# Rotary rows made three times by the projection, two batches spread by DMA, and new engine orders in a fused attention and expert layer

### What does this kernel compute?

```python
c_kv = x @ W_kv_down                                  # x: 32 x 256 x 128
k_rope = rotary(c_kv @ W_k_rope); q_rope = rotary(x @ W_q_rope)      # 32 wide
k, v, q = heads(c_kv @ W_k_up), heads(c_kv @ W_v_up), heads(x @ W_q) # 16 heads of 8
scores = (q . k + q_rope . k_rope) / sqrt(8 + 32), causal
x = layernorm(x + softmax(scores) @ v @ W_o)
probs = softmax(x @ Wg); topv, topi = top_k(probs, 2); topv /= sum(topv)
h = gelu(x @ Wu[e]); y = h @ Wd[e]                    # 8 experts, 128 -> 256 -> 128
x = layernorm(x + gelu(x @ W1) @ W2 + sum_e gate[e] * y[e])
```

### Which lines change?

Each of the two rotary weights is laid out three times (and three times with its halves swapped), so that the projection writes all three strips of 32 rows; q and k have a projection and a bank each. The rows are then rounded where they lie, and the strips that hold LO are overwritten in place (low_rope): there is no DMA between. Batches 0 and 1 are spread over the heads by VectorE, batches 2 and 3 by DMA (spread_by_dma). The three rows of a head part are interleaved by stride 3. The maxima are split behind the transposition (low_max), and HI and LO go to the stack by a DMA each. Wide weights, tokens and ones are loaded from ScalarE's queue. Norms are applied by ScalarE as x * rstd + shift, the shift made by VectorE; the gates come from one tanh. All orders are new: steps of up and down of batches 0 and 1 stand among the attention of later batches.

```diff
+LOW_ROPE = [slice(2 * DR, 3 * DR), slice(0, DR)]
-ATTN_WIDTHS = [D, D, D, 2 * DR, 2 * DR, D, D, NE]
+ATTN_WIDTHS = [D, D, D, 2 * ROPE_ROWS, 2 * ROPE_ROWS, D, D, NE]
 PE_ORDER:
-    ... score_group:3:5@6 score_group:3:6@4 values_step:2:5 score_group:3:7@2 router:0:0@5 up:0:0@0 ...
+    ... max_group:2:10@0 max_group:2:11@5 up:0:0@4 router:0:0@1 values_step:1:5 values_step:1:6 up:0:1@3
+    values_step:1:7 up:0:2@2 transpose_max:2:0@1 up:0:3@0 down:0:0@4 up:0:4@5 transpose_av:1:0@3 ...
 ACT_ORDER:
+    ... exp_group:1:11 gelu:0:0 gelu:0:1 up_scaled:0:2 gap_tangent:0:0 copy_max:2:0 copy_av:1:0 gelu:0:2
+    gelu:0:3 gelu:0:4 gelu:0:5 place_values:2:0 load_down:0:1 copy_attnT:1:0 exp_group:2:0 ...
 SP_ORDER:
-    load_wide:0:0 stack_rope:0:0 stack_heads:0:0 stack_rope:0:1 stack_heads:0:1 load_wide:0:1 ...
+    stack_heads:0:0 stack_heads:0:1 stack_heads:1:0 stack_max:0:0 stack_heads:1:1 stack_heads:2:0 stack_max:0:1
+    stack_heads:2:1 spread_by_dma:2:0 stack_max:1:0 spread_by_dma:2:1 stack_heads:3:0 stack_heads:3:1
+    spread_by_dma:3:0 stack_max:2:0 spread_by_dma:3:1 stack_max:3:0 store:0:0 ...
-            def stack_rope(n, part):
...
-                    engine.dma_start(rope_rows[at:at + rows, n % 2, side, :], roped[part][first:first + rows, n % 2]
-                                     ).then_inc(st_rope[n][part], 16)
+            def sum_rope(n, j):
+                engine.tensor_tensor(rope_sum[:, :, :], rope_products[:, :, 0, :], rope_products[:, :, 1, :], ALU.add)
+            def round_rope(n, j):
+                copy(rope_rows[:, n % 2, :, :], rope_sum[:, :, :])
+            def low_rope(n, side):
+                rows = LOW_ROPE[side]
+                here = rope_rows[rows, n % 2, side, :]
+                engine.tensor_tensor(here, rope_sum[rows, side, :], here, ALU.subtract)
+            def spread_by_dma(n, half):
+                heads = NH // SPREADS
+                row = rope_rows[:, n % 2].rearrange("p s t -> p (s t)")
+                engine.dma_start(stacks[0:ROPE_ROWS, n % ST_BUFS, half * heads:(half + 1) * heads].rearrange(
+                        "p h s t -> p h (s t)"),
+                    row.unsqueeze(1).to_broadcast([ROPE_ROWS, heads, 2 * T])).then_inc(st_spread[n][half], 16)
-                rows = [slice(at, at + HD) for at in range(ROPE_ROWS, MAX_ROWS, HD)]
+                rows = [slice(ROPE_ROWS + g, MAX_ROWS, 3) for g in range(3)]
+            def stack_max(n, j):
+                for part, made_by in [(HI, "copy_max"), (LO, "low_max")]:
+                    engine.wait_ge(*done(made_by, n, j))
+                    engine.dma_start(stacks[MAX_ROWS + part:MAX_ROWS + part + 1, n % ST_BUFS, maxima(n, j), 0, :],
+                                     max_rows[0:heads, n, j, part, :]).then_inc(st_max[n][j], 16)
             def project_rope(n, side):
+                of = [xT, ckvT][side]
                 for swapped in range(2):
-                    for j, (a, b) in enumerate([(HI, HI), (HI, LO), (LO, HI)]):
-                        for strip, (w, of) in enumerate([(wqr, xT), (wqr, xT), (wkr, ckvT), (wkr, ckvT)]):
...
+                    w = [part[:, swapped * ROPE_ROWS:(swapped + 1) * ROPE_ROWS] for part in (wqr, wkr)[side]]
+                    mm = three(bank[0:ROPE_ROWS, swapped * T:(swapped + 1) * T], w, of_batch(of, n))
+            def normed(norm, n, done_step):        # ScalarE, in place of VectorE's subtract and multiply
+                for t in range(NT):
+                    act.activation(tokens[:, n, t, :], tokens[:, n, t, :], ACT.Identity,
+                                   bias=shift[norm][:, n, t:t + 1], scale=rstd[norm][:, n, t:t + 1])
-                act.activation(gap_exp[:, n, :], gap[:, n, :], ACT.Exp, scale=UNSCALE)
+                act.activation(gap_tanh[:, n, :], gap[:, n, :], ACT.Tanh, scale=0.5 * UNSCALE)
```

More of the change, by code:

```diff
@@ L205, in steps_of, with signals_of, counted @@
     return found
+def signals_of(step, n, e):
+    return (1 if e == 0 else NT) if step == "add_expert" else SIGNALS.get(step, 1)
+def counted(name, order):
+    before, found = {}, {}
+    for step, n, j, _ in steps_of(order):
+        at = before.get(step, 0)
+        found[step, n, j] = (f"{name}_{step}", at)
+        before[step] = at + signals_of(step, n, j)
+    return found
 def run(order, steps):
-    for step, n, j, _ in steps_of(order):
+    for step, n, j, bank in steps_of(order):
         steps[step](n, j)
-def wait(engine, semaphore, value):
-    if value > 0:
-        engine.wait_ge(semaphore, value)
-def av_of_group(g):
-    return next(s for s, groups in enumerate(STEP_GROUPS) if g in groups)
 def build_layer(nc, x, x_turned, w_attn, w_up, w_down, tables, ones_rows, out):
@@ L288, in build_layer @@
         rstd = [sb(f"rstd{norm}", [P, NB, NT]) for norm in range(2)]
+        shift = [sb(f"shift{norm}", [P, NB, NT]) for norm in range(2)]
         x1T = parts("x1T", [P, NB, T])
@@ L307, in build_layer @@
         ld_rope = sem("ld_rope")
-        ld_wide = [sem(f"ld_wide{part}") for part in range(2 * NX // THIRD)]
+        ld_up = [sem(f"ld_up{part}") for part in range(N_THIRDS)]
+        ld_down = [sem(f"ld_down{part}") for part in range(N_THIRDS)]
         ld_x = [sem("ld_x_first"), sem("ld_x_rest")]
@@ L312, in build_layer @@
         st_heads = [[sem(f"st_heads{n}_{part}") for part in (HI, LO)] for n in range(NB)]
-        st_rope = [[sem(f"st_rope{n}_{part}") for part in (HI, LO)] for n in range(NB)]
-        st_max = [sem(f"st_max{i}") for i in range(sum(MAX_PIECES))]
+        st_spread = [[sem(f"st_spread{n}_{half}") for half in range(SPREADS)] for n in range(NB)]
+        st_max = [[sem(f"st_max{n}_{piece}") for piece in range(MAX_PIECES[n])] for n in range(NB)]
         st_out = sem("st_out")
-        pe_ckv = sem("pe_ckv")
@@ L387, in build_layer @@
-        for order, done in [(ACT_ORDER, act_v), (DVE_ORDER, dve_v)]:
-            taken = [n for step, n, _, _ in steps_of(order) if step == "place_values"]
-            made.update({("place_values", n, 0): (done, (i + 1) * N_V) for i, n in enumerate(taken)})
-        def maxima(n):
-            return neg_max[:, n].rearrange("p t (w a h) -> p t w a h", w=MAX_PIECES[n], a=2)
-        def shared_steps(engine, semaphores):
-            def wide_lo(n, j):
-                engine.wait_ge(act_wide_hi, 2 * (j + 1))
+        made, kind_sem = {}, {}
@@ new lines, in build_layer, with done, signal @@
+        for name, order in [("pe", PE_ORDER), ("act", ACT_ORDER), ("dve", DVE_ORDER), ("pool", POOL_ORDER)]:
+            found = counted(name, order)
+            for kind in sorted({kind for kind, _ in found.values()}):
+                kind_sem[kind] = sem(kind)
+            made.update(found)
+        def done(step, n, j, part=None):
+            kind, before = made[step, n, j]
+            return kind_sem[kind], before + (signals_of(step, n, j) if part is None else part)
+        def signal(step, n, j):
+            return kind_sem[made[step, n, j][0]]
@@ new lines, in maxima, with stack_free, spread_done @@
+        def maxima(n, j):
+            heads = NH // MAX_PIECES[n]
+            return slice(j * heads, (j + 1) * heads)
+        def stack_free(engine, n):
+            if n >= ST_BUFS:
+                engine.wait_ge(*done("score_group", n - ST_BUFS, N_GROUPS - 1))
+        def spread_done(engine, n, half):
+            if ("spread_rope", n, half) in made:
+                engine.wait_ge(*done("spread_rope", n, half))
+            else:
+                engine.wait_ge(st_spread[n][half], 16)
@@ L400, in wide_lo, with rope_rows_free, lane_steps, up_lo @@
+        def rope_rows_free(engine, n):
+            if n >= 2:
+                for half in range(SPREADS):
+                    spread_done(engine, n - 2, half)
+        def lane_steps(engine, steps_before=None):
+            def up_lo(n, j):
+                engine.wait_ge(*done("up_scaled", 0, j))
                 e = slice(j * THIRD, (j + 1) * THIRD)
-                engine.tensor_tensor(wide[LO][:, e, :], wide_in[:, 0, e, :], wide[HI][:, e, :],
-                                     ALU.subtract).then_inc(semaphores["wide_lo"], 1)
+                engine.tensor_tensor(up_w[LO][:, e, :], up_in[:, e, :], up_w[HI][:, e, :], ALU.subtract
+                                     ).then_inc(signal("up_lo", n, j), 1)
@@ L471, in place_steps @@
-        def place_steps(engine, scaled, done):
+                                     ).then_inc(signal("split_x", n, j), 1)
+            def sum_rope(n, j):
+                for side in range(2):
+                    engine.wait_ge(*done("rotate", n, side))
+                    if n >= 1:
+                        engine.wait_ge(*done("low_rope", n - 1, side))
+                engine.tensor_tensor(rope_sum[:, :, :], rope_products[:, :, 0, :], rope_products[:, :, 1, :], ALU.add
+                                     ).then_inc(signal("sum_rope", n, j), 1)
@@ new lines, in low_rope @@
+            def low_rope(n, side):
+                rows = LOW_ROPE[side]
```

(154 more changed lines are left out.)

881 lines of the change are left out of this document (391 added, 490 removed).

### Where does the old version spend its time?

The page is one execution under the profiler, slowest core; times in us unless marked ns, Lnnn a source line. Parts: engine busy times, 40 slices in busy tenths (PEclk is TensorE's granted clock), DMA queues, the critical chain, the costliest instruction groups (busy, mean ns, idle before and its releaser), DMA issues.

```text
span 158.5 us, 3536 instructions; the slowest of 8 cores (153.7 to 158.5 us)
## 1 busy us (share of the span) xinstructions
PE 133.4 (84%) x1336; PEld 101.5 (64%) x1336; DVE 103.0 (65%) x308; ACT 69.7 (44%) x142; POOL 50.9 (32%) x90
## 2 busy tenths in 40 slices
PE   6759389168794999579999999999999999999970
PEld 4427167034352368254776586899999999999960
DVE  4586766299997199284896774556654846746572
ACT  4267060132920047711588895560374954223200
POOL 8147962004880093721268860010110000101001
PEclk9999956968998799956999999999999999999996
DMA  6823869602598015200000000000010000010101
GB/s 124 228 87 77 103 100 103 89 13 103 129 109 161 4 30 78 28 0 4 0 4 4 0 4 4 0 2 4 0 30 3 6 0 0 0 37 2 33 0 33
DMA packets 7564, 6.89 MB, mean 43 GB/s; under 512 B 668, under 2 KB 6652, under 8 KB 7548
## 3 DMA queue, kind: packets, MB, share of 16 engines
q1 hardware_dynamic: 7404, 6.61, 23.7%
q10 hardware_dynamic: 144, 0.07, 0.1%
HBM read 4.12 MB, written 0.52 MB: 29 GB/s over the span
## 4 chain that ended last, share of the span: by engine, by line
PE 51%; issue 14%; DMA 10%; POOL 10%; DVE 7%; SPq 4%; ACT 1%; POOLq 1%; DVEq 0%
PE banks L702 16%; PE banks L538 15%; DMA rope_rows<-roped_lo 10%; PE avbank L647 6%; PE banks L628 4%; POOL probs L856 3%; PE banks L604 3%; PE banks L601 3%; SPq L450 2%; DVE stacks L924 2%; POOL roped_hi L422 2%; DVE neg_max L932 1%; DVE ident_bf L885 1%; POOL rope_sum L414 1%; POOL wide_lo L401 1%
## 5 line engine op out<-in xcount | busy, mean ns | idle before, releaser
L932 DVE TENSOR_REDUCE neg_max<-banks 128x2 f32<-128x512 f32 (+1 forms) x48 | 30.5, 684 | 8.5 <-PE banks L604 8.4
L702 PE MATMUL banks<-wide_in,hid_full 128*128 128x128 f32 x288 | 34.9, 275 | 0.0
L702 PEld LDWEIGHTS banks<-wide_in,hid_full 128*128 128x128 f32 x288 | 33.4, 192 | 0.1
L856 POOL TENSOR_SCALAR_AFFINE_SELECT probs<-probs 128x256 f32<-128x256 f32 (+1 forms) x48 | 26.1, 561 | 19.0 <-ACT probs L789 18.0
L789 ACT ACTIVATE probs<-banks 128x512 f32<-128x512 f32 x48 | 25.8, 608 | 10.5 <-PE banks L628 10.2
L817 ACT ACTIVATE hid_full<-banks 128x512 f32<-128x512 f32 x36 | 20.4, 603 | 21.4 <-PE banks L538 20.8
L601 PE MATMUL banks<-causal,ident_bf 128*128 128x256 bf16 (+1 forms) x48 | 17.8, 370 | 12.5 <-DVE neg_max L932 4.7
L1073 DVE SCALAR_TENSOR_TENSOR tokens<-banks,gates,tokens 128x128 f32<-128x128 f32 x64 | 19.5, 346 | 12.8 <-PE banks L702 12.6
L604 PE MATMUL banks<-stacks 120*128 120x256 f16 (+1 forms) x128 | 21.6, 286 | 0.0
L538 PE MATMUL banks<-x1T_hi,wide_hi 128*128 128x256 f16 x72 | 19.6, 273 | 0.0
L538 PE MATMUL banks<-x1T_hi,wide_lo 128*128 128x256 f16 x72 | 19.6, 273 | 0.0
(11 more groups left out here) (127 smaller groups left out, 187.2 us busy)
## 6 DMA issues: line engine op xcount, KB each, us to landing
wide_in<-w_up SPq DMA_DIRECT2D x3, 384.0 KB, 7.8
wide_in<-w_down SPq DMA_DIRECT2D x3, 384.0 KB, 4.7
stacks<-qk SPq DMA_DIRECT2D x8, 128.0 KB
stacks<-qk SPq DMA_DIRECT2D x8, 64.0 KB
tokens<-x SPq DMA_DIRECT2D x1, 512.0 KB, 9.5
out<-tokens SPq DMA_DIRECT2D x4, 128.0 KB, 1.8
xT_in<-x_turned SPq DMA_DIRECT2D x1, 384.0 KB, 5.9
rope<-rope_tables SPq DMA_DIRECT2D x1, 256.0 KB, 4.8
```

Source lines behind the costliest of these rows:

```text
L702: mm = pe.matmul(bank[:, t * D:(t + 1) * D], hid_full[:, e, at_token:at_token + P], wd[:, e, c, :], start=(c == 0), stop=(c == NF - 1))
L856: pool.affine_select(out=block_of, in_=block_of, compare_op=ALU.is_ge, fill=0.0, base=0, pattern=[[0, heads], [1, P]], channel_multiplier= ...
L932: dve.tensor_reduce(maxima(n)[:, t, piece, HI, first:first + nh], bank_of["max_group", n, g].rearrange("p (h k) -> p h k", h=nh), AX_X, AL ...
```

### How fast was the old version?

| | |
|---|---|
| time, median of 3 runs | 160.48 us (159.66 to 160.71) |
| the profiled execution's own time | 160.43 us |
| its span, slowest core (all cores) | 158.5 us (153.7 to 158.5) |
| TensorE matmul busy | 133.4 us, 84% |
| VectorE busy | 103.0 us, 65% |
| ScalarE busy | 69.7 us, 44% |
| GpSimd busy | 50.9 us, 32% |
| granted TensorE clock, mean | 0.928 on the slowest core |

### What was expected?

TensorE bounds from 70 us; before, stacked operands and VectorE's maxima set the pace. Filling 10 to 11 us idle, plus 2 clock, less 2 projection and 2 new waits, gives about 9 off 160.5: 151.5 us, range 146 to 157.5.

### Faster or slower?

New time over old: 0.937, so faster.

The changed kernel takes 149.38 us (median of 10 executions, 148.68 to 151.0). The kernel before, on the same chip in the same rounds, takes 160.26 us (158.29 to 161.59). The ratio is 0.937, with an interval of 0.9326 to 0.9415, so the change saves 10.1 us by the ratio (9.4 to 10.8). The predicted time was 151.5 us.

The account below looks back on a forecast made before the run.

Parts of the forecast that it names:

- VectorE held by the rotary transfer: In 20 to 33 us VectorE waits before batch 1's rotary spread for a 10.5 us transfer, starving TensorE; the change removes it.
- About 15 us taken from VectorE: Half of the spreads (5.4 us), most of the first norm's 3.3 us and smaller pieces: about 15 of 103 us.
- 10 to 11 us of early idle time filled: In the first 70 us, 10 to 11 of TensorE's 20 us of idle time were expected to be filled.
- Two us back from the clock, less two for the projection: 2 us gained from a clock kept up; about 2 us lost to 12 wide matmuls a batch at 0.11 us.
- Two us of new waits: A deduction of 2 us from the gain for new waits, with no place given.
- Experts in attention's gaps at 40 to 50 us: TensorE has only 6.5 of 10 us there; batch 0's and 1's expert products go into such gaps.
- Three MB of spreads off the path if early enough: The spreads by DMA move 3 MB and stay off the path if early enough.
- The rival: In-order queues block each other, ScalarE's switches intervene, spreads delay batches 2 and 3: 163 us; slower by over 1% 0.08.
- ScalarE has the slack: ScalarE gets the norms, DMA issues and more table loads, but has half of its time free.

### Why the prediction came out right, and which of its terms did not

**The main cause.** The change saves 10.1 us by the ratio (9.4 to 10.8), by filling TensorE's idle time in the first 70 us. On one core, core 2, TensorE's busy time is nearly equal in both kernels (128.7 and 128.5 us). There its idle time in 20 to 70 us fell from 14.7 to 5.5 us, and the core's span from 155.5 to 146.8 us. The cause is the lighter path to the stacked operands together with an order laid out for it; no part that was run alone saved the time:
- With batches 2 and 3 spread by VectorE again, and all else of the change kept, the ratio to the kernel before was 0.968 in place of 0.937: 4.9 us lost (2.7 to 7.2), of which 4.4 us stood on the chain as copies of 1.1 to 2.1 us.
- With the experts' steps moved behind attention, and all else kept, it was 1.056 (168.85 us).
- With all of the new steps in the old orders it was 1.067 (168.75 us), with the expert steps early on the old steps 1.095 (174.78 us), and with only batch 2's spread by DMA on the old kernel 1.035 or 1.027, by where the two DMAs stood in the queue.

**VectorE held by the rotary transfer: right.** The prediction said that in 20 to 33 us VectorE stood in front of a copy that waited for a 10.5 us transfer. It stood there 3.1 us, until 31.1 us. Moving that one copy of the kernel before behind five reductions, with nothing else changed, gave 156.6 us beside 159.0 (ratio 0.983). In the changed kernel the transfer is gone, and TensorE works 9.77 of 10 us in 20 to 30 us (8.00 before).

**About 15 us taken from VectorE: too much.** Its busy time fell by 11.1 us on the slowest core (103.0 to 91.9). The spreads gave 5.8 us and the last step of the norms 5.7, but the rotary products, made on three strips now, rose from 2.8 to 5.4 us, and the shifts of the norms are new with 1.4 us; the prediction had named neither.

**10 to 11 us of early idle time filled: too much.** The slowest core filled 8.0 us (20.0 to 12.0). The start got no shorter there: the first pass of maxima began at 21.0 us, at 20.3 before. On the core whose clock stayed at 1.00 it began at 15.95 us.

**Two us back from the clock, less two for the projection: near in the mean, 2.2 us off on the slowest core.** The sum had TensorE's busy time unchanged. It fell by 2.2 us on the slowest core (133.4 to 131.2), by 0.2 us on core 2 and by 1.0 us in the mean of the eight. On the slowest core the granted clock rose where TensorE waits less, from 0.68 to 0.87 in 20 to 30 us and from 0.79 to 0.87 up to 1.00 in 50 to 80 us, but it fell from 0.98 to 0.50 in 10 to 20 us; 0.50 is the lower of the two levels, 1.2 GHz. So the projection was dearer than its 12 matmuls at 0.11 us: batch 0's took 2.60 us on the chain, 0.22 us each, most of them at the lower level. The core whose clock was 1.00 in that stretch paid the 0.11 us, and had a span of 142.8 us against 148.9.

**Two us of new waits: too much.** Ahead of the tail they are within the 8.0 us already, and the tail grew by 0.6 us. So the sum by the traces is 8.0 + 2.2 - 0.6 = 9.6 us. The forecast was 10 or 11 + 2 - 2 - 2, which is 8 or 9, and it took the 9. The filled idle time was 2 to 3 us too high, the busy time missed 2.2 us and the new waits were 1.4 us too dear: the misses partly cancelled, so that the time came out so close is in part luck.

**Experts in attention's gaps at 40 to 50 us: the wrong step for that stretch.** The prediction had the expert products of batches 0 and 1 go into such gaps as the 3.5 us that TensorE was idle there. They begin only near 63 us. The gap closed (9.72 of 10 us busy) because attention's own maxima and scores came denser: 118 matmuls in the ten us where there were 68. What the early experts do lies later: with their steps taken out from among attention TensorE was idle 7.65 us in 70 to 110 us of core 2, with them 0.16. That is no price of theirs, as the kernel before, without them and in its own order, was idle 0.51 us there.

**Three MB of spreads off the path if early enough: right, and the condition decided it.** The rival, that queues and spreads would cost more than they give, had its time put at 163 us. The kernel before with batch 2 alone spread by DMA met that mechanism: 163.7 us with the two DMAs ahead of a small maxima transfer (DMA share 1.05 in that stretch), 164.3 us with them behind it, where TensorE then stood 4.37 us for them. That these times lie near 163 is chance, as only this part of the change was in them. The Trainium skill, DMA: Bandwidth & Descriptors, section "Issuing engines are not separate DMA queues", says that transfers run on the same 16 DMA engines and interleave whichever engine started them. By that a small urgent transfer shares with the large ones, and the share of 1.05 agrees; all of these transfers came from SyncE's queue, so that the issuing engine makes no difference is not shown here. The changed kernel issues the first spread 11 us ahead of its use, with no weight load between, and shows no wait for it.

**ScalarE has the slack: right.** It rose from 69.7 to 81.0 us of busy time, with six table loads of 1.28 us in place of four, and no wait of TensorE for it stands among the largest.

What stays open: how the 10 us divide between relief and order, beyond the 4.9 us for the spreads of batches 2 and 3. The rotary rows in place, which take the 10.5 us transfer out, were not undone alone in the changed kernel. The run with late experts kept an attention spaced for early ones, and the arrangement of early experts on the old steps was only one of many. The norms on ScalarE, the tangent for the exponential and the split of the maxima were not run alone.

### What carries over to other kernels?

A copy moved from a busy engine to DMA paid here only where its transfer was issued well ahead of its use (768 KB took 6.2 us to land as the median, and 9.3 us from issue to use where other large transfers shared the engines) and not ahead of a small transfer that a chain waited for; look for both places in the order first. With in-order queues, time the parts in the order they are meant for: here the new steps in the old order cost 6.7%, the early experts on the old steps 9.5%, and all of it together gained 6.3%. Where an engine is named as idle, look whether it stands in front of an instruction that others behind it don't need: moving one such copy gained 1.7%.

### What did the runs show of the hardware that was not expected?

With the spreads back on VectorE, two equal copies took 2.63 and 1.21 us. The timeline of both, and of GpSimd beside the first:

```profile
43.92 2.63 DVE L897 COPY stacks<-rope_rows 96x4096 f16<-96x4096 f16 x1
48.27 1.21 DVE L897 COPY stacks<-rope_rows 96x4096 f16<-96x4096 f16 x1
```

```profile
43.83 1.64 POOL L354 TENSOR_TENSOR up_w_lo<-up_in,up_w_hi 128x768 f16<-128x768 f32 x1
45.42 1.39 POOL L836 TENSOR_SCALAR_AFFINE_SELECT probs<-probs 128x256 f32<-128x256 f32 x1
```

GpSimd subtracted two SBUF tiles from 43.83 to 45.47 us, and the slow copy ended at 46.55 us, about the ordinary 1.21 us after that. GpSimd's next instruction took 1.39 us, where its group's mean in the changed kernel is 0.52. The kernel before shows the same once more, with VectorE's two copies first:

```profile
14.99 3.07 DVE L924 COPY stacks<-rope_rows 96x4096 f16<-96x4096 f16 x2
15.33 1.65 POOL L406 TENSOR_TENSOR xT_lo<-xT_in,xT_hi 128x256 f16<-128x256 f32 x1
16.94 1.70 POOL L422 TENSOR_TENSOR roped_hi<-rope_products 128x256 f16<-128x256 f32 x1
```

Another GpSimd instruction of that last kind took 0.73 us, and a copy alone 1.22. These times fit two engines that take turns in such instructions instead of running them together; that is an inference from two overlaps, and no run took it apart.

The cores of one execution of the changed program, all with the same work, had spans of 142.8 to 148.9 us. In 10 to 20 us the granted clock was 1.00 on the shortest and 0.50 on the longest:

```profile
10.00:20.00 10.00, 7.15 (x65) 5.61 (x66) 8.89 (x15) 4.25 (x10) 4.68 (x5) 1.00 0.52 156
```

That core got through 65 matmuls in the stretch, the longest one through 30. The matmuls of the longest core slow down from 8.9 us on. In 5 to 8 us TensorE had been busy 1.89 us on it and 1.72 us on the shortest, nearly the same; for the next cast it stood 1.40 us on the longest core and 0.78 us on the shortest. What sets the level apart between cores that do the same work stays open.
